# Weights behind the second quarter of x, unit 0's k operands on ScalarE's queue, and the best two experts in two halves

## The chip, the cores and the metric

One core of one Trainium2 chip runs the kernel in one launch. The metric is the device time of an execution in microseconds. The engines are TensorE (PE), VectorE (DVE), ScalarE (ACT), GpSimd (POOL) and SyncE (SP); SP only issues transfers, ScalarE and GpSimd issue some beside their work.

## The reference

```python
x = L0_attn_x                                  # (2, 1024, 256), float32
xn = _layernorm(x, axis=-1)
x = x + attn(xn, Wq, bq, Wk, bk, Wv, bv, Wo, bo) + ffn(xn, Wr, Wg, Wu, Wd)
# attn: 16 heads of 16, causal softmax(q k / 4) v, then Wo and bo
# ffn: 8 experts, the best 2 of xn @ Wr for each token, softmax over the two logits,
#      out += w_e * ((clip(silu(xn @ Wg[e]), -7, 7) * (xn @ Wu[e])) @ Wd[e])
```

## The kernel before

The 2048 tokens are 16 tiles of 128 rows. x comes in four quarters of four tiles, each one transfer on SP's queue (`load_x`). VectorE takes the statistics of a quarter ("stats"), GpSimd the inverse deviation ("rstd"), VectorE normalises ("ln"), TensorE transposes ("xnt", two blocks for a quarter) and ScalarE copies the result from PSUM. ScalarE begins by issuing the weights in six transfers (`load_weights`): wqk, bqk, wvr, bv, wo and bo, 1.16 MB together.

Q and K are made for eight heads at a time in blocks of 512 tokens ("qk1" and "qk2", the two halves of a contraction over 256). Each result is cut into three bfloat16 parts: ScalarE writes the first ("hi") and second ("mid"), VectorE the rest between ("resid"), GpSimd the third ("lo"). SP stores the parts to a tensor in HBM, three transfers for a pair of Q and K blocks (`store`), and loads them again in the order in which attention wants them (`load`): attention goes in eight units of four heads of one batch, and a unit's operands `packq` and `packk` have 96 rows (six products of the parts times 16) in two halves of 512 tokens. Each half of an operand comes in three transfers, of 48, 32 and 16 rows. A load waits until the store of its half has landed (`qk_out`).

For each unit TensorE first makes the scores row by row ("nat", 48 chunks, lines 1238 to 1247), and VectorE takes the row maxima ("max", lines 975 to 988). The negated maxima go as three more rows into `packq` ("negate", "neg"). Then TensorE makes the scores again, transposed ("s"), ScalarE takes the exponential ("exp"), GpSimd masks the diagonal ("mask"), and TensorE weighs v ("pv"). v and the router's logits come of one product for each of the 16 tiles ("v", lines 1193 to 1203), which ScalarE copies to `v` and `lg`.

The experts' part starts from `lg`: `best_two` finds the eight largest logits of every row, one instruction for a tile, `where_best` their indices, `one_hot` turns the best two into a 0/1 table `hots`. From it TensorE counts ("route"), VectorE gives each token its place ("place", "rows", "tiles"), TensorE makes the list ("list"), and 39 tiles of gathered tokens pass through the experts.

The order of the work on every engine is made when the kernel is built, by a list scheduler (`Planner`, `make_plan`). Each job has an engine, a length, the jobs that it follows and a due time; at each step the job is taken that can start first, and of jobs that can start together on an engine the one with the smaller due time. Transfers share one modelled rate, in the order in which they are issued. The engines then execute their lists strictly in order (`walk`) and wait on semaphores. v has the due times 10000 + 600t, the first chunks of unit 0 have 5000, and the products of the first four Q and K blocks 6, 7, 16 and 17; the transposes of quarter q have 10q. No more than two v blocks are held in PSUM at a time in the plan (`ROOM`).

The functions that the change touches, with the lines of the profile:

Of the kernel before, what the change touches and what calls it, by code (L numbers as in the profile page):

```python
# [28 lines left out]
ALU = mybir.AluOpType  # L29
# [125 lines left out]
class Planner:  # L155
# [100 lines left out]
def make_plan():  # L256
# [20 lines left out]
    for n, (ns, due) in enumerate(((1100, -30), (2000, 30), (1800, 31))):  # L277
        job("POOL", ("const", n), ns, due=due)
    job("SP", ("ones",), 500, [("POOL", ("const", 1))], due=2000, lag=2000, size=73728)
    job("ACT", ("weights",), 3200, due=-50, lag=2000, size=1.2e6)  # L280
    for q in range(4):
        job("SP", ("x", q), 500, lag=2000, due=-10, size=524288)
        job("DVE", ("stats", q), 1900, [("SP", ("x", q))], due=10 * q)
# [30 lines left out]
    def dve(stage, ns, after, due, frees=None):  # L314
        job("DVE", stage, ns, after, due, frees=frees)

    dve(("top",), 1200, [("ACT", ("v", NT - 1))], 60000)
    dve(("topi",), 2300, [("DVE", ("top",))], 60001)
    job("ACT", ("gates",), 216, [("DVE", ("topi",))], 60001)
    dve(("hot",), 1000, [("DVE", ("topi",))], 60002)  # L320
    pe(("route",), 1400, [("DVE", ("hot",))], 100, takes=("route",), mode="b")
    dve(("place",), 3700, [("PE", ("route",))], 60003, frees=("route",))
    for k in range(2):
        dve(("rows", k), 2300, [("DVE", ("place",))], 60004)
# [11 lines left out]
    for u in range(UNITS):  # L336
        b, g = divmod(u, G)
        for c in range(2):
            after = [("SP", ("store", 4 * b + 2 * (g // 2) + c))]
            if u >= SLOTS:  # L340
                after += [("PE", ("s", NS * (u - SLOTS + 1) - 1, UH - 1))]
            due = 8 + 10 * c if u == 0 else 60000 + c if u == 1 else nat_due(u, 0) - 30000 + c
            for r in range(len(RUNS)):
                job("SP", ("load", u, c, r), 900, after, due, lag=2500 if u else 4500, size=131072)

    for u in range(UNITS):
        for m in range(NCH):
            width, due = chunk_width(m), nat_due(u, m)
            after = [("SP", ("load", u, int(m >= EARLY), len(RUNS) - 1))]
            pe(("nat", u, m), width / 2.4 + 2, after, due, ("nat", u, m), "b")  # L350
            dve(("max", u, m), width * 1.04 + 72, [("PE", ("nat", u, m))], due, ("nat", u, m))
    for x, (u, c0, c1) in enumerate(NEGS):
# [111 lines left out]
def build(nc, x_d, wqk_d, wvr_d, bqk_d, bv_d, wo_d, bo_d, wexp_d, out_d):  # L464
    with ExitStack() as ctx:
# [181 lines left out]
        def span_rows(q):  # L647
            return slice(4 * q, 4 * q + 4)
# [5 lines left out]
        def _(sp):  # L654
# [19 lines left out]
            def load(u, c, r):  # L674

                b, g = divmod(u, G)
                grp, h0 = divmod(UH * g, H // 2)
                if u >= SLOTS:
                    wait_filled(sp, ("s", NS * (u - SLOTS + 1) - 1, UH - 1))
                sp.wait_ge(qk_out[c], 16 * PARTS * (2 * b + grp + 1))  # L680
                row, *first, length = RUNS[r]
                for op, pack in enumerate((packq, packk)):
                    src = qk_d[op, grp, first[op]:first[op] + length, :, h0:h0 + UH, T * b + BANK * c:T * b + BANK * (c + 1)]
                    sp.dma_start(pack[row:row + HD * length, u % SLOTS, c, :, :],
                                 src.rearrange("r d h t -> (r d) h t")).then_inc(pack_in[u % SLOTS][c], 16)
# [135 lines left out]
        @block.scalar  # L821
        def _(act):
            def load_weights():
                act.dma_start(wqk[:, :, :, :], wqk_d).then_inc(wqk_in, 16)
                act.dma_start(bqk[:, :, :], bqk_d).then_inc(wqk_in, 16)
                act.dma_start(wvr[:, :, :], wvr_d).then_inc(wvr_in, 16)
                act.dma_start(bv[:, :], bv_d).then_inc(wvr_in, 16)
                act.dma_start(wo[:, :, :], wo_d).then_inc(wo_in, 16)
                act.dma_start(bo[:, :], bo_d.partition_broadcast(P)).then_inc(wo_in, 16)

            def store_xn(q):
                act.wait_ge(xn_ready, 4 * (q + 1))
                act.dma_start(xn_d[P * 4 * q:P * 4 * (q + 1), :].rearrange("(t p) d -> p t d", p=P),
                             xn[:, span_rows(q), :]).then_inc(xn_out, 16)

            def copy_xnt(q, c):
                bank = wait_filled(act, ("xnt", q, c))
# [81 lines left out]
            walk("ACT", {"weights": load_weights, "ln": store_xn, "xnt": copy_xnt, "v": copy_v, "hi": qk_hi_part, "mid": qk_mid_part, "gates": gates, "exp": exps,  # L919
                         "y": copy_y, "yt": copy_yt, "half_yt": copy_yt_half, "xgt": copy_xgt, "tanh": silu_gate, "yo": copy_yo})  # L920


# [1 line left out]
        def _(dve):  # L924
# [119 lines left out]
                    dve.wait_ge(residual_ready, t + 1)  # L1044
                dve.tensor_tensor(x[:, t, :], psum[:, bank, 0:D], x[:, t, :], ALU.add).then_inc(freed[bank], 1)

            def best_two():

                wait_freed(dve, ("v", NT - 1))
                for t in range(NT):  # L1050
                    ins = dve.max(top[:, t, :], lg[:, t, :])
                ins.then_inc(top_ready, 1)

            def where_best():
                dve.wait_ge(top_ready, 1)
                for t in range(NT):
                    ins = dve.max_index(topi[:, t, :], top[:, t, :], lg[:, t, :])
                dve.tensor_tensor(dl[:, :], top[:, :, 1], top[:, :, 0], ALU.subtract).then_inc(gate_logit, 1)
                chain(route_step, ins)

            def one_hot():
                chain(route_step, dve.tensor_copy(topf[:, :, :], topi[:, :, 0:2]))
                dve.wait_ge(consts, 3)
                for k in range(2):
                    ins = dve.tensor_tensor(hot[:, k, :, :], iota8[:, :].unsqueeze(1).to_broadcast([P, NT, E]),
                                            topf[:, :, k:k + 1].to_broadcast([P, NT, E]), ALU.is_equal)
                chain(route_step, ins)
                dve.tensor_tensor(hots[:, :, :], hot[:, 0, :, :], hot[:, 1, :, :], ALU.add).then_inc(hots_ready, 1)

            def place_slots():  # L1070

# [86 lines left out]
        def _(pe):  # L1158
# [45 lines left out]

            def route():

                pe.wait_ge(hots_ready, 1)
                bank, full = wait_room(pe, ("route",))
                pe.matmul(psum[:, bank, 0:P], lower[:, :], hots[:, :, :], start=True, stop=False, skip_group_check=True)
                for t in range(NT - 1):  # L1210
# [197 lines left out]
```

## Time and profile before

| | |
|---|---|
| median of 3 runs | 447.82 us (446.0 to 447.9) |
| the profiled execution | 449.27 us |
| its span, first to last instruction | 447.5 us |
| busy: TensorE, VectorE, ScalarE, GpSimd | 95%, 71%, 53%, 43% |
| mean granted clock of TensorE | 0.985 |

The profile is one execution. A group of instructions is shown with its line, its tile, its count and its time; the bracket at a line's end is how long the engine stood idle before it and what ended that time. The granted clock is 1.00 at TensorE's full speed (2.4 GHz) and 0.50 at its lower level (1.2 GHz). "q1" is SP's queue of transfers and "q10" ScalarE's.

### The profile page before, as it was taken

To read this page: it belongs to the slowest core of one execution; us is meant where nothing else is said; L and a number is where in the kernel's file an instruction comes from. 1 tells how busy PE (TensorE), PEld (TensorE's weight loads), DVE (VectorE), ACT (ScalarE), POOL (GpSimd) and SP (SyncE) were. 2 spreads that over 40 slices of the span, in tenths; PEclk is the share of its full clock that TensorE was granted. 3 is DMA by queue.
4 is the path that set the end of the run, shared out by engine and by line. 5 is a ranking of instruction groups with operands and counts; after the bars stand their busy time and mean duration, and the time that the engine had idled before them with its cause. 6 is when DMAs were issued, how large, how long until landed. Compare 5 with 4: busy or idle time off the path is not lost.

```text
span 447.5 us, 8423 instructions
## 1 busy us (share of the span) xinstructions
PE 423.1 (95%) x2851; PEld 256.0 (57%) x2851; DVE 318.0 (71%) x1015; ACT 237.6 (53%) x551; POOL 194.2 (43%) x223
## 2 busy tenths in 40 slices
PE   7899897789789999999999998999999999999996
PEld 7586242334576346467666685665846667675333
DVE  3935999999889768854766644769376886891396
ACT  1463165575124775744753545445575453575992
POOL 4330035438357236447846187224763256411510
PEclk9899799999989999999999999999999999999999
DMA  8169629347966229333985079505794244210492
GB/s 266 35 179 237 198 96 236 97 137 274 256 189 205 72 47 270 110 105 112 251 231 185 5 243 233 211 25 175 200 274 151 85 150 141 101 25 4 160 309 97
DMA packets 40373, 71.34 MB, mean 159 GB/s; under 512 B 5893, under 2 KB 30598, under 8 KB 40332
## 3 DMA queue, kind: packets, MB, share of 16 engines
q0 software_dynamic: 9360, 39.99, 28.0%
q1 hardware_dynamic: 27996, 27.54, 24.8%
q10 hardware_dynamic: 2976, 3.29, 2.4%
q8 instruction: 23, 0.38, 0.4%
q14 instruction: 18, 0.15, 0.1%
HBM read 55.85 MB, written 15.60 MB: 160 GB/s over the span
## 4 chain that ended last, share of the span: by engine, by line
PE 65%; DVE 10%; DMA 8%; ACT 6%; POOL 6%; issue 6%; POOLq 0%; SPq 0%; ACTq 0%; DVEq 0%
PE psum L1285 12%; PE psum L1342 12%; PE psum L1246 11%; PE psum L1265 9%; PE psum L1351 6%; DMA xg<-xn_rows,token 5%; ACT probs L876 5%; PE psum L1201 3%; DVE psum L984 3%; PE psum L1325 2%; PE psum L1177 2%; POOL probs L814 2%; DMA x<-in_x 2%; PE psum L1332 2%; PE psum L1294 1%
## 5 line engine op out<-in xcount | busy, mean ns | idle before, releaser
L876 ACT ACTIVATE probs<-psum 128x512 f32<-128x512 f32 (+1 forms) x320 | 151.6, 579 | 33.7 <-PE psum L1265 33.2
L984 DVE CUSTOM_DVE_ANT_0 psum<-psum,maskrow 128x128 f32<-128x128 f32 (+3 forms) x256 | 121.6, 506 | 32.4 <-PE psum L1246 32.4
L987 DVE TENSOR_REDUCE mxa<-psum 128x1 f32<-128x512 f32 x128 | 87.8, 686 | 16.0 <-PE psum L1246 15.8
L1246 PE MATMUL psum<-packk,packq 96*128 96x512 bf16 (+3 forms) x384 | 95.4, 332 | 1.7 <-DVE mxa L987 0.6
L1265 PE MATMUL psum<-packq,packk 99*128 99x512 bf16 (+3 forms) x384 | 90.3, 327 | 2.7 <-DVE resid L956 1.5
L1285 PE MATMUL psum<-probs,v 128*32 128x512 f32 (+3 forms) x768 | 74.4, 493 | 3.1 <-POOL probs L814 2.9
L1246 PEld LDWEIGHTS psum<-packk,packq 96*128 96x128 bf16 x384 | 35.1, 98 | 51.2 <-issue 16.7
L1265 PEld LDWEIGHTS psum<-packq,packk 99*128 99x128 bf16 x384 | 32.9, 97 | 45.8 <-issue 14.0
L814 POOL TENSOR_SCALAR_AFFINE_SELECT probs<-probs 128x512 f32<-128x512 f32 (+1 forms) x48 | 38.4, 801 | 46.9 <-ACT probs L876 46.8
L799 POOL DMA_INDIRECT expert_rows<-yo,slots x39 | 39.4, 1011 | 27.8 <-ACT yo L917 17.3
L781 POOL DMA_INDIRECT xg<-xn_rows,token x39 | 37.8, 968 | 30.9 <-PE psum L1332 21.6
L911 ACT ACTIVATE tanh<-psum 128x256 f32<-128x256 f32 x39 | 15.0, 384 | 64.3 <-PE psum L1342 62.3
L1342 PE MATMUL psum<-xgt,wexp 128*128 128x128 f32 x384 | 48.3, 281 | 0.3
L1342 PEld LDWEIGHTS psum<-xgt,wexp 128*128 128x128 f32 x384 | 46.9, 197 | 2.6 <-issue 1.8
L793 POOL DMA_INDIRECT wexp<-in_wexp,wrow x24 | 23.2, 967 | 55.9 <-PE psum L1351 46.0
L1144 DVE SCALAR_TENSOR_TENSOR tanh<-tanh,psum 128x256 f32<-128x256 f32 x39 | 16.3, 419 | 38.4 <-ACT tanh L911 38.0
L767 POOL TENSOR_TENSOR stage<-resid,stage 128x512 bf16<-128x512 f32 x16 | 20.9, 1313 | 49.0 <-ACT stage L854 48.9
L1285 PEld LDWEIGHTS psum<-probs,v 128*32 128x32 f32 x768 | 19.4, 108 | 33.2 <-issue 26.7
L1177 PE MATMUL psum<-xnt,wqk 128*128 128x512 f32 x64 | 33.4, 636 | 1.0 <-DVE negt L1011 0.7
L917 ACT ACTIVATE yo<-psum 128x256 f32<-128x256 f32 x39 | 15.1, 387 | 33.5 <-PE psum L1351 30.5
L1342 PE MATMUL psum<-xgt,xnt 128*128 128x128 f32 x240 | 29.4, 276 | 0.0
L1342 PEld LDWEIGHTS psum<-xgt,xnt 128*128 128x128 f32 x240 | 28.3, 192 | 2.0 <-issue 1.6
(127 smaller groups left out, 482.2 us busy)
## 6 DMA issues: line engine op xcount, KB each, us to landing
qk_parts<-stage SPq DMA_DIRECT2D x24, 256.0 KB, 2.7
stage<-expert_rows SPq DMA_DIRECT2D x16, 256.0 KB, 4.8
packq<-qk_parts SPq DMA_DIRECT2D x16, 192.0 KB, 5.0
packk<-qk_parts SPq DMA_DIRECT2D x16, 192.0 KB, 6.5
x<-in_x SPq DMA_DIRECT2D x4, 512.0 KB, 9.0
packq<-qk_parts SPq DMA_DIRECT2D x16, 128.0 KB, 6.4
packk<-qk_parts SPq DMA_DIRECT2D x16, 128.0 KB, 7.5
xn_rows<-probs ACTq DMA_DIRECT2D x4, 512.0 KB, 11.6
```

The lines of the kernel that those rows point to most:

```text
L781: pool.indirect_dma_start(out=xg[:, i % 2, :], out_offset=None, in_=xn_d, in_offset=bass.IndirectOffsetOnAxis(ap=token[:, i:i + 1], axis=0))\
L799: pool.indirect_dma_start(out=z_d, out_offset=bass.IndirectOffsetOnAxis(ap=slots[:, i:i + 1], axis=0), in_=yo[:, i % 2, :], in_offset=None ...
L814: pool.affine_select(out=cols, in_=cols, compare_op=ALU.is_ge, fill=0.0, base=0, pattern=pattern, channel_multiplier=-1).then_inc(probs_ma ...
L876: act.activation(probs[:, g % RING, h, 0:width], psum[:, bank, 0:width], ACT.Exp, scale=SCALE)\
L984: ins = dve.tensor_tensor_reduce(out=chunk, in0=chunk, in1=maskrow[:, BANK - width:], scale=1.0, scalar=NEG, op0=ALU.add, op1=ALU.max, acc ...
L987: ins = dve.tensor_reduce(into, chunk, op=ALU.max, axis=AX.X)
L1177: return pe.matmul(psum[:, bank, :], wqk[:, op, c, P * grp:P * (grp + 1)], xnt_moe[:, c, cols], start=c == 0, stop=c == DC - 1)
L1246: pe.matmul(psum[:, bank, 0:width], packq[0:MAXROW, u % SLOTS, i // HALF, h, P * (i % HALF):P * (i % HALF + 1)], packk[0:MAXROW, u % SLOTS ...
L1265: ins = pe.matmul(psum[:, bank, at:at + width], packk[0:KROWS, u % SLOTS, j // HALF, h, P * (j % HALF):P * (j % HALF + 1)], packq[0:KROWS, ...
L1285: ins = pe.matmul(psum[32 * h:32 * h + 32, bank, t0:BANK], v[:, TB * b + j, at:at + 32], probs[:, g % RING, h, begin:begin + width], start ...
L1342: ins = pe.matmul(psum[:, bank, P * m:P * (m + 1)], wexp[i % WSLOTS][:, at:at + P], xgt[:, i % 2, c, :], start=c == 0, stop=c == DC - 1)
L1351: ins = pe.matmul(psum[:, bank, 0:D], hid[:, i % 2, P * c:P * (c + 1)], wexp[i % WSLOTS][:, at:at + D], start=c == 0, stop=c == DC - 1)
```

## The change

ScalarE's weights wait for the second quarter of x to land, and the planner is told of it. The loads of unit 0 are split: SP loads `packq` alone and ScalarE loads `packk` by a new function; the other units stay as they were. The search for the best two experts runs in two halves of eight tiles, the first of which depends on the first eight v tiles alone and is due at 26 to 28, beside the front's other work; the second half and all that follows keep their due times. TensorE's "route" waits for both.

```diff
-    job("ACT", ("weights",), 3200, due=-50, lag=2000, size=1.2e6)
     for q in range(4):
         job("SP", ("x", q), 500, lag=2000, due=-10, size=524288)
+    job("ACT", ("weights",), 3200, [("SP", ("x", 1))], due=-50, lag=2000, size=1.2e6)
...
-    dve(("top",), 1200, [("ACT", ("v", NT - 1))], 60000)
-    dve(("topi",), 2300, [("DVE", ("top",))], 60001)
-    job("ACT", ("gates",), 216, [("DVE", ("topi",))], 60001)
-    dve(("hot",), 1000, [("DVE", ("topi",))], 60002)
-    pe(("route",), 1400, [("DVE", ("hot",))], 100, takes=("route",), mode="b")
+    for r in range(2):
+        dve(("top", r), 620, [("ACT", ("v", TB * (r + 1) - 1))], 60000 if r else 26)
+        dve(("topi", r), 1180, [("DVE", ("top", r))], 60001 if r else 27)
+        dve(("hot", r), 520, [("DVE", ("topi", r))], 60002 if r else 28)
+    job("ACT", ("gates",), 216, [("DVE", ("topi", 1))], 60001)
+    pe(("route",), 1400, [("DVE", ("hot", 1))], 100, takes=("route",), mode="b")
...
-                job("SP", ("load", u, c, r), 900, after, due, lag=2500 if u else 4500, size=131072)
+                job("SP", ("load", u, c, r), 900 if u else 480, after, due, lag=2500 if u else 4500, size=131072)
+                if u == 0:
+                    job("ACT", ("load", u, c, r), 480, after, due, lag=4500, size=131072)
...
-                for op, pack in enumerate((packq, packk)):
+                for op, pack in enumerate((packq, packk) if u else (packq,)):
...
             def load_weights():
+                act.wait_ge(x_in[1], 16)
...
+            def load_first_k(u, c, r):
+                act.wait_ge(qk_out[c], 16 * PARTS)
+                row, _, first, length = RUNS[r]
+                act.dma_start(packk[row:row + HD * length, 0, c, :, :],
+                              qk_d[1, 0, first:first + length, :, 0:UH, BANK * c:BANK * (c + 1)].rearrange("r d h t -> (r d) h t"))\
+                    .then_inc(pack_in[0][c], 16)
...
-            def best_two():
-                wait_freed(dve, ("v", NT - 1))
-                for t in range(NT):
+            def best_two(r):
+                wait_freed(dve, ("v", TB * (r + 1) - 1))
+                for t in range(TB * r, TB * (r + 1)):
                     ins = dve.max(top[:, t, :], lg[:, t, :])
...
-                pe.wait_ge(hots_ready, 1)
+                pe.wait_ge(hots_ready, 2)
```

`where_best` and `one_hot` take the half `r` in the same way: eight index searches each, then the copy, the two comparisons and the sum over that half's columns.

## Rows read from the trace of the kernel before

**Rows 1.** The page's busy times: us, share of the span, instructions.
```profile
PE 423.1 (95%) x2851; PEld 256.0 (57%) x2851; DVE 318.0 (71%) x1015; ACT 237.6 (53%) x551; POOL 194.2 (43%) x223
```

**Rows 2.** Stretches: us, busy time and count by engine, granted clock, DMA share, GB/s.
```profile
28.90:38.50 9.60, 9.60 (x47) 8.06 (x46) 0.06 (x2) 4.42 (x20) 0.00 (x0) 1.00 1.08 210
...
46.90:60.00 13.10, 11.02 (x28) 4.11 (x29) 12.04 (x38) 2.80 (x5) 1.74 (x2) 0.74 0.34 107
60.00:95.00 35.00, 28.85 (x150) 11.39 (x152) 33.88 (x98) 22.39 (x44) 16.79 (x14) 1.00 0.67 170
...
150.00:400.00 250.00, 247.33 (x1782) 156.19 (x1779) 171.15 (x551) 137.80 (x324) 121.19 (x132) 1.00 0.52 149
```

**Rows 3.** Timeline of VectorE to 40 us: start, length, line, tile, count, idle time before.
```profile
6.59 1.41 DVE L937 BATCH_NORM_STATS2 stats<-x 128x6 f32<-128x256 f32 x4 [5.02 <-DMA x<-in_x]
...
9.26 1.41 DVE L937 BATCH_NORM_STATS2 stats<-x 128x6 f32<-128x256 f32 x4 [0.64 <-DMA x<-in_x]
...
11.19 2.83 DVE L947 TENSOR_SCALAR probs<-x,mv,rstd 128x256 f32<-128x256 f32 x8
...
38.47 0.30 DVE L984 CUSTOM_DVE_ANT_0 psum<-psum,maskrow 128x128 f32<-128x128 f32 x1 [9.54 <-PE psum L1246]
```

**Rows 4.** Timeline of TensorE to 40 us, in the same columns.
```profile
2.01 8.77 PE L1162 MATMUL psum<-ident 128*128 128x128 f32 x60 [2.01 <-POOLq L756]
...
12.71 3.41 PE L1170 MATMUL psum<-ident,probs 128*128 128x128 f32 x16 [1.93 <-DVE probs L947]
15.91 3.83 PE L1177 MATMUL psum<-xnt,wqk 128*128 128x512 f32 x8
...
23.91 1.91 PE L1170 MATMUL psum<-ident,probs 128*128 128x128 f32 x16
...
28.30 9.95 PE L1201 MATMUL psum<-wvr,xnt 128*128 128x264 f32 x44
38.09 0.76 PE L1246 MATMUL psum<-packk,packq 96*128 96x128 bf16 x5
```

**Rows 5.** One microsecond of the stretches behind TensorE's idle time.
```profile
13.00:14.00 1.00, 1.00 (x8) 1.00 (x5) 1.00 (x5) 0.40 (x1) 0.00 (x0) 0.50 0.11 12
```

**Rows 6.** Timeline of ScalarE and its issues ("ACTq") to 24 us.
```profile
0.78 0.44 ACTq L824 DMA_DIRECT2D wqk<-in_wqk  x1
...
4.38 1.28 ACT L838 ACT_TABLE_LOAD   x1 [4.38 <-issue]
```

**Rows 7.** Transfers: issuing queue, count, KB each, us from issue to landing.
```profile
wqk<-in_wqk ACTq DMA_DIRECT2D x1, 512.0 KB, 4.6
...
bo<-in_bo ACTq DMA_DIRECT2D x1, 128.0 KB, 7.4
```

**Rows 8.** SP's issues from the timeline, and transfers' time to landing.
```profile
24.11 5.47 SPq L671 DMA_DIRECT2D qk_parts<-stage  x6
...
32.41 0.43 SPq L684 DMA_DIRECT2D packk<-qk_parts  x1
...
packk<-qk_parts SPq DMA_DIRECT2D x1, 64.0 KB, 5.1
...
qk_parts<-stage SPq DMA_DIRECT2D x24, 256.0 KB, 2.7
```

**Rows 9.** SP's queue in 33:35, then in 41:43: packets, MB, share of 16 engines.
```profile
q1 hardware_dynamic: 375, 0.34, 114.4%
...
q1 hardware_dynamic: 323, 0.31, 44.6%
```

**Rows 10.** Chain of waits, in order of time: start, us, what.
```profile
43.32 1.04 DVE top L1051 x16
...
71.33 2.18 DVE topi L1057 x17
...
75.71 0.65 DVE topf L1062
...
76.38 1.83 DVE hot L1065 x2
```

More of the change, by code:

```diff
@@ L279, in make_plan @@
     job("SP", ("ones",), 500, [("POOL", ("const", 1))], due=2000, lag=2000, size=73728)
-    job("ACT", ("weights",), 3200, due=-50, lag=2000, size=1.2e6)
     for q in range(4):
         job("SP", ("x", q), 500, lag=2000, due=-10, size=524288)
+    job("ACT", ("weights",), 3200, [("SP", ("x", 1))], due=-50, lag=2000, size=1.2e6)
+    for q in range(4):
         job("DVE", ("stats", q), 1900, [("SP", ("x", q))], due=10 * q)
@@ L349, in make_plan @@
             after = [("SP", ("load", u, int(m >= EARLY), len(RUNS) - 1))]
+            if u == 0:
+                after += [("ACT", ("load", u, int(m >= EARLY), len(RUNS) - 1))]
             pe(("nat", u, m), width / 2.4 + 2, after, due, ("nat", u, m), "b")
@@ L917, in copy_yo @@
                 act.mul(yo[:, i % 2, :], psum[:, bank, 0:D], 0.5).then_inc(freed[bank], 1)
-            walk("ACT", {"weights": load_weights, "ln": store_xn, "xnt": copy_xnt, "v": copy_v, "hi": qk_hi_part, "mid": qk_mid_part, "gates": gates, "exp": exps,
+            walk("ACT", {"weights": load_weights, "load": load_first_k, "ln": store_xn, "xnt": copy_xnt, "v": copy_v, "hi": qk_hi_part, "mid": qk_mid_part, "gates": gates, "exp": exps,
                          "y": copy_y, "yt": copy_yt, "half_yt": copy_yt_half, "xgt": copy_xgt, "tanh": silu_gate, "yo": copy_yo})
@@ L1045, in add_projection, with where_best, one_hot @@
                 dve.tensor_tensor(x[:, t, :], psum[:, bank, 0:D], x[:, t, :], ALU.add).then_inc(freed[bank], 1)
-            def best_two():
-                wait_freed(dve, ("v", NT - 1))
-                for t in range(NT):
+            def best_two(r):
+                wait_freed(dve, ("v", TB * (r + 1) - 1))
+                for t in range(TB * r, TB * (r + 1)):
                     ins = dve.max(top[:, t, :], lg[:, t, :])
                 ins.then_inc(top_ready, 1)
-            def where_best():
-                dve.wait_ge(top_ready, 1)
-                for t in range(NT):
+            def where_best(r):
+                dve.wait_ge(top_ready, r + 1)
+                for t in range(TB * r, TB * (r + 1)):
                     ins = dve.max_index(topi[:, t, :], top[:, t, :], lg[:, t, :])
-                dve.tensor_tensor(dl[:, :], top[:, :, 1], top[:, :, 0], ALU.subtract).then_inc(gate_logit, 1)
+                if r:
+                    dve.tensor_tensor(dl[:, :], top[:, :, 1], top[:, :, 0], ALU.subtract).then_inc(gate_logit, 1)
                 chain(route_step, ins)
-            def one_hot():
-                chain(route_step, dve.tensor_copy(topf[:, :, :], topi[:, :, 0:2]))
+            def one_hot(r):
+                rows = slice(TB * r, TB * (r + 1))
+                chain(route_step, dve.tensor_copy(topf[:, rows, :], topi[:, rows, 0:2]))
                 dve.wait_ge(consts, 3)
                 for k in range(2):
-                    ins = dve.tensor_tensor(hot[:, k, :, :], iota8[:, :].unsqueeze(1).to_broadcast([P, NT, E]),
-                                            topf[:, :, k:k + 1].to_broadcast([P, NT, E]), ALU.is_equal)
+                    ins = dve.tensor_tensor(hot[:, k, rows, :], iota8[:, :].unsqueeze(1).to_broadcast([P, TB, E]),
+                                            topf[:, rows, k:k + 1].to_broadcast([P, TB, E]), ALU.is_equal)
                 chain(route_step, ins)
-                dve.tensor_tensor(hots[:, :, :], hot[:, 0, :, :], hot[:, 1, :, :], ALU.add).then_inc(hots_ready, 1)
+                dve.tensor_tensor(hots[:, rows, :], hot[:, 0, rows, :], hot[:, 1, rows, :], ALU.add).then_inc(hots_ready, 1)
             def place_slots():
```

## The prediction

> **What bounds the kernel now.** I read the page's busy shares first, then the sums over stretches, then the timelines of the first 40 us engine by engine, then the transfers. TensorE is busy for 423.1 of 447.5 us [rows 1], so the time is TensorE's work plus 24 us in which it stands idle. The stretches say where [rows 2]: from 150 to 400 us it is busy for 247.3 of 250, so nothing is to be had there but by starting earlier. In 28.9 to 38.5 it is full too, while VectorE does 0.06 of 9.6 us; from 46.9 VectorE is the full one (12.0 of 13.1, then 33.9 of 35 us up to 95) and TensorE idles 2.1 and 6.2 us. So the front has three stages: TensorE waits for data, then VectorE waits for TensorE, then TensorE waits for VectorE. The change touches all three.
>
> In the first stage, x's first quarter lands at 6.59 and the second at 9.26, by the VectorE rows that wait for them [rows 3]. TensorE's warm-up ends at 2.01 + 8.77 = 10.78, it then idles 1.93 us, and the 16 transposes of the first two quarters take 3.41 us where the same 16 later take 1.91 [rows 4]: after the idle time the granted clock is 0.50, the 1.2 GHz level [rows 5]. The first Q and K products start at 15.91.
>
> **The weights' issue is moved.** ScalarE now waits for x's second quarter and then issues six transfers, 1.16 MB. Before, it issued them from 0.78 until its table load at 4.38 [rows 6], beside x. The two queues shared the DMA engines about evenly: 512 KB of x landed at 6.6, 512 KB of wqk at 0.78 + 4.6 = 5.4 [rows 3, 6, 7]. With x alone, the second quarter's time above a start of about 1.9 us (an estimate; the first issue alone ends at 0.78 + 0.44) is between half of the 7.4 that it took, which gives 5.6, and little less than before, say 7.5. I take 6.2, as the last transfers of a queue trail its mean, and 4.8 for the first quarter. VectorE then does statistics 0 and 1 in 2.03 us each (6.59 to 8.62) to 8.9, then eight normalisations in 2.83 to 11.7 [rows 3]. TensorE's warm-up still ends at 10.8; the first quarter's transposes follow at once and the second's at 11.8, each half of 1.91. They end at 12.8, with no idle time to lower the clock. That is 15.91 - 12.8 = 3.1 us earlier: 1.9 of idle time and 1.5 of half clock, less small gaps.
>
> This needs the weights by 12.8. Issued at 6.2, wqk takes 4.6 beside other traffic [rows 7], so 10.8; with the slowest weight's 7.4 it is 13.6, and from 7.5 it is 14.9. I take 10.8, since it has x's last two quarters in front of it for half its way only. ScalarE is held until 6.2, issues for 3.6 us to 9.8 and loads its table (1.28) to 11.1 [rows 6]; its first copy is due at 11.3, so the issue costs nothing while x lands before 6.4, and 1 us if x lands at 7.5.
>
> Next comes VectorE: statistics 2 and 3 (2.03 each) and the third normalisation (1.42) end at 17.1. By the planner's due times the third quarter's transposes stand behind the products of the first (due 6 and 7 against 20), which are done at 12.8 + 3.6 = 16.4. So I give 0.7 back there. The first chunk of unit 0's row maxima, which VectorE takes up at 38.47, follows TensorE's order: it starts on TensorE at 38.09 behind fourteen v products [rows 4]. It comes 3.1 - 0.7 = **2.4 us earlier**. The ends: 3.3 (no stall, and the half clock wholly saved) and 0.9 later than that choice, 1.5, where one more v product (44 matmuls for 11 products in 9.95 us: 0.9 each) [rows 4] is put ahead of the chunk. With weights late it is nothing.
>
> **The first k operands go by ScalarE's queue.** SP's twelve issues for unit 0 become six, the six others go to ScalarE. Behind SP's loads stand only unit 1's loads and later ones. Each issue is some 0.43 us [rows 8], so the first half's last operand is issued 3 x 0.43 = 1.3 us sooner; before, it landed at 32.41 + 5.1 = 37.5, 0.6 ahead of its first use at 38.09. The stores ahead of it move with the products by 2.2 to 3.1 us, so it lands by about 34.5 even if its transfer gains nothing, and TensorE gets there at 38.09 - 2.4 = 35.7. So I cost it at **nothing**: the v products hide it. ScalarE pays 6 x 0.43 = 2.6 us of issue in a stretch where it is busy 4.4 of 9.6 [rows 2]. Without that cover, each microsecond of late operands is one of TensorE's.
>
> How far could it gain? In 33 to 35 us the queue of loads had the DMA engines to itself, and 375 packets took 114.4% of the engines' time; in 41 to 43, beside ScalarE's queue, 323 packets of loads took 44.6% [rows 9]. The second queue left the loads' own pace where it was, 160 to 190 packets a microsecond. The Trainium skill (DMA: Bandwidth & Descriptors, "Issuing engines are not separate DMA queues") says that issuing from several engines saves only issue time, since all run on the same 16 DMA engines; the trace agrees so far as these two rows go. By that rule the operands come 1.3 us sooner at most by this edit; were it wrong and two queues doubled the pace, the first half's time behind the last store (issued by 24.11 + 5.47 = 29.6 and landed some 2.3 later, so 37.5 - 31.9 = 5.6) [rows 8] would be 2.8.
>
> **The best two experts in halves.** The sixteen top-8 searches took 1.04 us, sixteen index searches 2.18, the widening copy 0.65 and the comparisons 1.83 [rows 10], all in the stretches where VectorE is full. The first half can run when the first eight v tiles are copied, due 26 to 28 against VectorE's next work, the maxima: in VectorE's 9.54 us of waiting [rows 3]. Moved out of the full stretch: 0.52 + 1.09 + about 1.2 = 2.8; the smaller second instructions keep their fixed part, 0.2 estimated, so 2.6. The first half costs nothing as long as it lies in the wait, which even after the shift is over 6 us; if it came late, its cost would come before the maxima, and the gain is nil. TensorE idles 2.1 + 6.2 = 8.3 of the 48 us from 46.9 to 95, and the rest of the time it has other work to fill with, so I count half of it: **1.3 us** (ends 0 and 2.6). TensorE's routing step now waits for the second half alone, behind which nothing new queues.
>
> **Sum.** -2.4 + 0 - 1.3 = -3.7. The profiled execution took 449.27 (span 447.5 and 1.8 around it), 1.45 over the median, so 445.6 for it and 447.82 - 3.7 = **444.1 us** for the median. From 150 on TensorE is full, so the shift is carried to the end but for the changed order.
>
> **Rivals.**
> *Weights become the wait* (0.07). TensorE stands from 12.8 until wqk lands. The 1.93 us of idle time before cost 3.41 - 1.91 = 1.5 us in clock; a wait to 15.9 would do the same to the products, whose eight take 3.6 us at full clock, and give 1.8 us later than now; with the halves' 1.3 still gained, about 448.3. For it: the slow end above, 14.9; against it: wqk landed first of all, in 4.6.
> *ScalarE is held by its own loads* (0.13), the side on which it gets slower. ScalarE works in order; its load of k waits for the store of that half to land, and the copies of v, the next halves' roundings and so the second store stand behind it. A store is three issues of 0.43, and the last lands 2.7 after its own begins [rows 8], so 3.6 after the first. If the planner puts the two groups of loads where the stores have only just gone, ScalarE stands twice for up to 3.6, TensorE fills two banks of v (1.8 us of cover) and stops, with the clock down behind it: 2 x 3.6 - 1.8 + 1.5 = 6.9 against 3.7 gained, so 451.0. It decides from 2.0 us of wait at each load (2 x 2.0 - 0.3 = 3.7). Against it: ScalarE's list is made with the store's landing in it.
> *The gain is not carried* (0.25). The front starts earlier, but VectorE's stretch or the tail's order gives it back; only 0 to 2 of 3.7 are left, 446.5. For it: VectorE is full for 50 us behind the first maxima, and every engine's list is written anew.
> *Two queues do double the pace* (0.07). The first half lands at about 34.5 - 2.8 = 31.7, the planner has put the chunk in front of v products, and VectorE starts up to 6 us earlier: 2.4 becomes 5, with 1.3 that is 441.5. The row of 41 to 43 speaks against it.
>
> **How the numbers follow.** The forecast has 0.48 and its own range of 442 to 445.5. A measurement of this kernel can tell 0.5%, 2.2 us, from no change: forecast and fourth rival are faster by more (0.55, with a little of the third: 0.57). The third and half of the first are the same (0.26), the second and what the new order may cost besides are slower (0.17). For eight in ten: 440.5 at the low end, below the doubled pace; at the high end 449.8, which leaves out most of the held ScalarE.
>
> **What would show it.** Right: x's quarters land near 4.8 and 6.2; no idle time at 10.8 and a granted clock of 1.00 from 12 to 17; first Q and K products near 12.8; first maximum near 36; half of the searches ahead of it. Wrong: TensorE waiting for wqk; ScalarE idle ahead of a load; k's packets in both queues at the pace that one queue had does not refute me, a doubled pace does. If the first maximum is 2.4 us earlier and the end is not, the third rival is right.

## The result, and the profile after

The changed kernel took 455.23 us, the median of 10 runs (453.36 to 461.0), against 447.86 for the kernel before on the same chip: a ratio of 1.0155 with the interval [1.0114, 1.0196]. It is 7.4 us slower where I forecast 3.7 faster, and it lies outside my range. The profiled execution took 456.07 (span 454.1). Here and below, ratios and their intervals are of undisturbed runs alone, so one may differ from that of two medians.

The time is not lost in the long middle. Here are the stretches of after (PE, PEld, DVE, ACT and POOL busy, then granted clock, DMA share, GB/s), those that answer to [rows 2] first:

```profile
28.90:38.50 9.60, 9.60 (x42) 7.50 (x41) 3.21 (x30) 4.58 (x18) 2.27 (x2) 1.00 0.89 247
46.90:60.00 13.10, 11.02 (x37) 4.02 (x36) 13.00 (x46) 4.29 (x7) 3.88 (x4) 1.00 1.02 338
60.00:75.00 15.00, 13.88 (x33) 4.41 (x34) 14.05 (x41) 3.56 (x7) 1.80 (x2) 0.54 0.61 106
60.00:95.00 35.00, 30.83 (x125) 11.19 (x125) 32.63 (x100) 16.82 (x33) 11.64 (x10) 0.80 0.46 113
150.00:400.00 250.00, 245.77 (x1787) 153.52 (x1787) 167.44 (x540) 138.61 (x324) 125.03 (x138) 1.00 0.54 155
400.00:456.00 56.00, 49.43 (x361) 25.81 (x359) 31.74 (x80) 36.57 (x87) 12.34 (x14) 1.00 0.37 119
```

And two stretches of before that [rows 2] does not have:

```profile
60.00:75.00 15.00, 13.63 (x50) 5.15 (x49) 14.79 (x67) 9.46 (x18) 5.84 (x6) 1.00 0.80 181
400.00:456.00 56.00, 42.77 (x317) 20.92 (x315) 25.81 (x62) 33.01 (x78) 10.21 (x12) 1.00 0.35 115
```

From 150 to 400 TensorE works as much as before (245.8 against 247.3 us). What differs is how much it still has to do at 400: 49.43 - 42.77 = 6.7 us more, nearly the whole loss. So the kernel comes late to 150, and the cause lies in front of it. One place shows at once: from 60 to 75 TensorE is as busy as before, but at a granted clock of 0.54 where before had 1.00, and it does 33 matmuls instead of 50.

The next place is the first 20 us. TensorE's timeline of after (start, busy time, operation, in brackets the idle time before it and what ended it), which answers to [rows 4]:

```profile
2.00 8.54 PE L1179 MATMUL psum<-ident 128*128 128x128 f32 x60 [2.00 <-POOLq L762]
10.38 1.91 PE L1187 MATMUL psum<-ident,probs 128*128 128x128 f32 x16
14.80 5.51 PE L1218 MATMUL psum<-wvr,xnt 128*128 128x264 f32 x16 [2.51 <-DMA bv<-in_bv]
20.15 3.60 PE L1194 MATMUL psum<-xnt,wqk 128*128 128x512 f32 x8
...
42.89 0.49 PE L1263 MATMUL psum<-packk,packq 96*128 96x128 bf16 x3
```

VectorE's timeline, which answers to [rows 3]:

```profile
4.39 1.41 DVE L952 BATCH_NORM_STATS2 stats<-x 128x6 f32<-128x256 f32 x4 [2.81 <-DMA x<-in_x]
6.32 1.40 DVE L952 BATCH_NORM_STATS2 stats<-x 128x6 f32<-128x256 f32 x4
8.25 2.83 DVE L962 TENSOR_SCALAR probs<-x,mv,rstd 128x256 f32<-128x256 f32 x8
...
34.99 0.64 DVE L1066 MAX8 top<-lg 128x8 f32<-128x8 f32 x8 [2.95 <-ACT lg L877]
45.61 0.64 DVE L1066 MAX8 top<-lg 128x8 f32<-128x8 f32 x8 [5.26 <-ACT lg L877]
46.17 0.28 DVE L999 CUSTOM_DVE_ANT_0 psum<-psum,maskrow 128x128 f32<-128x128 f32 x1
```

And the weights' transfers of the first 14 us (KB, us from issue to landing), which answer to [rows 7]:

```profile
wqk<-in_wqk ACTq DMA_DIRECT2D x1, 512.0 KB, 4.7
wvr<-in_wvr ACTq DMA_DIRECT2D x1, 264.0 KB, 4.1
bqk<-in_bqk ACTq DMA_DIRECT2D x1, 2.0 KB, 7.8
bv<-in_bv ACTq DMA_DIRECT2D x1, 1.0 KB, 6.6
```

Read together: x comes early, as forecast (first statistics at 4.39, the second quarter's right behind them), the transposes follow the warm-up without idle time, and wqk has landed at 5.86 + 4.7 = 10.6. But TensorE doesn't go on with Q and K. Four v products (sixteen matmuls) stand in front of them in its new list. They wait 2.51 us for the 1 KB bias `bv`, and behind that idle time the granted clock falls to 0.50 (16 to 19 us): they take 5.51 us, where sixteen take 3.6 at full clock (44 in 9.95, [rows 4]). The first Q and K products start at 20.15 instead of 15.91 [rows 4], and the first row maximum at 46.17 instead of 38.47 [rows 3]. Of these 7.7 us, 4.2 are there at the products, and the first chunk on TensorE is 4.8 late (42.89 against 38.09, [rows 4]). The other 2.9 are VectorE's: in the new list the second half of the top-8 search (45.61) stands ahead of the first maximum, and it waits for `lg`. ScalarE's timeline shows why `lg` is late:

```profile
41.75 3.34 ACTq L840 DMA_DIRECT2D xn_rows<-probs  x1
45.13 0.37 ACT L876 COPY v<-psum 128x256 f32<-128x256 f32 x1 [3.35 <-issue]
```

The copies of the last v tile stand behind a store whose issue alone holds ScalarE for 3.34 us. In before the longest of these issues took 2.00.

### The profile page after: what moved, and what is told of

It is laid out like the page before. It is cut to its first block, busy times and chain, and to the rows that moved or that the text cites. A ratio compares the mean times of both kernels' runs of the same rounds, so it can differ in the third digit from the quotient of the medians.

```text
span 454.1 us, 8429 instructions
## 1 busy us (share of the span) xinstructions
PE 427.4 (94%) x2851; PEld 254.2 (56%) x2851; DVE 316.2 (70%) x1019; ACT 237.0 (52%) x551; POOL 194.5 (43%) x223
## 4 chain that ended last, share of the span: by engine, by line
PE 68%; DVE 11%; POOL 5%; ACT 5%; DMA 5%; issue 4%; ACTq 1%; POOLq 0%; SPq 0%; DVEq 0%
PE psum L1302 13%; PE psum L1359 12%; PE psum L1263 12%; PE psum L1282 10%; PE psum L1368 7%; ACT probs L891 5%; DVE psum L999 4%; PE psum L1218 3%; PE psum L1194 3%; DVE mxa L1002 2%; PE psum L1342 2%; DMA xg<-xn_rows,token 2%; POOL probs L820 2%; PE psum L1349 2%; PE psum L1311 1%
## 5 line engine op out<-in xcount | busy, mean ns | idle before, releaser
L1263 PE MATMUL psum<-packk,packq 96*128 96x512 bf16 (+3 forms) x384 | 98.4, 338 | 2.9 <-DVE mxa L1002 0.8
L1002 DVE TENSOR_REDUCE mxa<-psum 128x1 f32<-128x512 f32 x128 | 87.7, 685 | 12.3 <-PE psum L1263 12.1
L1282 PE MATMUL psum<-packq,packk 99*128 99x512 bf16 (+3 forms) x384 | 91.9, 331 | 3.0 <-DVE resid L971 1.1
L1302 PE MATMUL psum<-probs,v 128*32 128x512 f32 (+3 forms) x768 | 76.1, 502 | 5.2 <-POOL probs L820 4.5
L1359 PE MATMUL psum<-xgt,wexp 128*128 128x128 f32 x384 | 46.7, 276 | 0.1
L1359 PEld LDWEIGHTS psum<-xgt,wexp 128*128 128x128 f32 x384 | 45.6, 192 | 1.7 <-issue 0.6
L1194 PE MATMUL psum<-xnt,wqk 128*128 128x512 f32 x64 | 32.2, 615 | 1.0 <-ACT lg L877 1.0
```

Source lines behind the costliest of these rows:

```text
L1002: ins = dve.tensor_reduce(into, chunk, op=ALU.max, axis=AX.X)
L1194: return pe.matmul(psum[:, bank, :], wqk[:, op, c, P * grp:P * (grp + 1)], xnt_moe[:, c, cols], start=c == 0, stop=c == DC - 1)
L1263: pe.matmul(psum[:, bank, 0:width], packq[0:MAXROW, u % SLOTS, i // HALF, h, P * (i % HALF):P * (i % HALF + 1)], packk[0:MAXROW, u % SLOTS ...
L1282: ins = pe.matmul(psum[:, bank, at:at + width], packk[0:KROWS, u % SLOTS, j // HALF, h, P * (j % HALF):P * (j % HALF + 1)], packq[0:KROWS, ...
L1302: ins = pe.matmul(psum[32 * h:32 * h + 32, bank, t0:BANK], v[:, TB * b + j, at:at + 32], probs[:, g % RING, h, begin:begin + width], start ...
L1359: ins = pe.matmul(psum[:, bank, P * m:P * (m + 1)], wexp[i % WSLOTS][:, at:at + P], xgt[:, i % 2, c, :], start=c == 0, stop=c == DC - 1)
```

## Experiments: the weights

In what follows "before's lists" means that no engine's order is changed. All ratios are against the kernel before.

**The wait alone, before's lists.** One line in `load_weights`; the planner is told nothing.

```diff
             def load_weights():
+                act.wait_ge(x_in[1], 16)
```

> The kernel before with its lists unchanged; only ScalarE waits for x's second quarter before it issues the weights. Order theory (the loss is the four v products that the planner put ahead of the Q and K products): no v product stands in front, the Q and K products start at 12.5 to 13, 3 us earlier than before's 15.91, and the time is 444 to 446. Landing theory (TensorE waits for the small bias transfer bqk, which landed at 14.1 in the changed kernel, whatever the order): TensorE idles from 12.2 to 14.1, the clock falls, the products start at 14.2 and the first two blocks end near 19.7 as before; the time is 447 to 449.

Measured: 447.58, ratio 0.9996 [0.9964, 1.0028]. TensorE:

```profile
14.36 3.70 PE L1178 MATMUL psum<-xnt,wqk 128*128 128x512 f32 x8 [1.75 <-DMA bqk<-in_bqk]
```

The first Q and K products come 1.6 us sooner than in the trace of before, not 3.1: after the transposes TensorE stands 1.75 us for the 2 KB bias `bqk`, which takes 7.4 us to land while wqk, issued ahead of it, takes 4.9. Moving the transfers is not what costs 7 us.

Nor is the 1.6 us a sure gain, for the trace of before is a late one. Two of the runs below execute before's lists and change nothing in the first 27 us. The first of them (the doubled chunks on the kernel before) has this front:

```profile
11.98 1.07 PE L1170 MATMUL psum<-ident,probs 128*128 128x128 f32 x8 [1.50 <-DVE probs L947]
13.35 1.09 PE L1170 MATMUL psum<-ident,probs 128*128 128x128 f32 x8 [0.30 <-DVE probs L947]
14.28 3.60 PE L1177 MATMUL psum<-xnt,wqk 128*128 128x512 f32 x8
```

```profile
36.60 0.30 DVE L984 CUSTOM_DVE_ANT_0 psum<-psum,maskrow 128x128 f32<-128x128 f32 x1 [9.54 <-PE psum L1247]
```

Here the transposes run at a granted clock of 1.00 behind 1.50 us of idle time. The other (the loads put in by hand) keeps 1.00 even behind 2.57 us and has its products at 14.95 and its first maximum at 37.27. So before pays the half clock in some executions only, and against these two the wait alone (14.36, first maximum at 36.78) has gained next to nothing, which fits its 447.58. Every front in this document is read from one execution, and comparisons of less than about 2 us between fronts are to be read with that in mind.

**The biases first.** `bqk` and `bv` are issued ahead of the wait, wqk and wvr behind it; on before's lists, and on after's.

> The same, with the two small transfers bqk and bv issued ahead of the wait. Landing theory: wqk's own landing at about 10.6 is now what counts, no idle time at 12.2, Q and K products from 12.3 at full clock, the first chunk about 3.5 us earlier than 38.09, 444 to 445. Order theory alone: no different from the run without this edit.

> The changed kernel with its lists unchanged and bqk and bv issued ahead of the wait. Landing theory: the v products no longer wait for bv (14.75) but start at 12.2 with full clock, the Q and K products start at 15.8 instead of 20.15, and of the 7 us that were lost 4 to 5 come back: 449 to 451. Order theory alone: the v products still stand in front, but if it is their place and not their wait that costs, the Q and K products start 3.6 us behind the transposes in any case and the time stays above 452.

Measured: 447.11, ratio 0.9984 [0.9950, 1.0018], and 455.08, ratio 1.0199 [1.0083, 1.0314]. TensorE on before's lists, then on after's:

```profile
14.24 5.40 PE L1178 MATMUL psum<-xnt,wqk 128*128 128x512 f32 x8 [1.93 <-DMA wqk<-in_wqk]
```

```profile
15.21 3.83 PE L1218 MATMUL psum<-wvr,xnt 128*128 128x264 f32 x16 [2.46 <-DMA wvr<-in_wvr]
```

A miss. The bias now lands in 1.7 us, but wqk takes 8.2, and the first products start about where they did (14.24 against 14.36, and 15.21 against 14.80). Whatever is issued first, something is missing until 14 to 15 us. On after's lists the v products ran at full clock this time and Q and K began at 18.87 instead of 20.15; the time did not follow.

**What holds the weights until 14 us.** Beside x and the weights runs one more transfer, SP's spreading of ones (72 KB into three partitions of `packk`). Here SP holds it until the weights have landed.

```diff
                 sp.wait_ge(consts, 2)
+                sp.wait_ge(wvr_in, 32)
+                sp.wait_ge(wqk_in, 32)
                 sp.dma_start(packk[MAXROW:KROWS, :, :, :, :].rearrange("p s c h t -> p (s c h t)")
...
```

> Before's lists, weights behind the second quarter of x, and the transfer that spreads the ones held until the weights have landed. If that transfer's many small packets are what the bias (7.4 us) trails behind, the bias lands near wqk, at 11 to 12, and the first Q and K products start near 12.8 instead of 14.36; if x's last two quarters are, it stays near 14.0.

> Before's lists with the weights behind the second quarter of x and the ones' transfer behind the weights, timed: its first maximum was at about 34.3 against 38.5 of before. If the shift of the front is carried (as my prediction had it: microsecond for microsecond from 150 us on), 447.5 - 4 = 443.5; if it is not carried, 446.5 to 447.5.

Measured: 445.1 in one run, then 445.62 as the median of 12 runs, ratio 0.9950 [0.9924, 0.9976]. The timed kernel's first products, and its bias:

```profile
11.37 1.91 PE L1173 MATMUL psum<-ident,probs 128*128 128x128 f32 x16
13.22 3.67 PE L1180 MATMUL psum<-xnt,wqk 128*128 128x512 f32 x8
```

```profile
bqk<-in_bqk ACTq DMA_DIRECT2D x1, 2.0 KB, 5.1
```

The wait for the weights is gone (the single run had the products at 12.07; the two differ in when the warm-up ends). So it was the ones' transfer that the last of the weights trailed behind. The first maximum is at 35.62, 2.9 us sooner than in the trace of before and 1.0 to 1.7 sooner than in the two executions above. The median is 2.2 lower (1.1 to 3.4 by the interval), so here a gain of the front reaches the end.

**The weights' part alone, and with v behind the weights.** The first is the weights' hunk of the change on the kernel before. In the second, and in the whole change with the same line, the planner is also told that v needs the weights; until then its job for v depended on `xnt` alone.

```diff
-([("DVE", ("v_ones",))] if t == 0 else [])
+([("DVE", ("v_ones",)), ("ACT", ("weights",))] if t == 0 else [])
```

> The kernel before with the weights' part of the change alone, in code and planner. Order theory (the planner, which does not know that v needs weights, puts four v products ahead of the first Q and K products; Q and K start at 19 to 20 instead of 15.9): it carries most of the loss, 452 to 456. If it is the other two parts that cost: 446 to 449.

> The kernel before with the weights' part alone, and the planner told that the first v product follows the weights. Order theory: the v products stand behind the Q and K products again, and of the 5.4 us that the weights' part alone cost nearly all comes back: 446 to 449. If it stays at 452 or more, it is any new order that costs, not the four v products.

> The changed kernel with one more edge in the planner: the first v product follows the weights. Order theory: the Q and K products come first again and start at 12.5 to 14.2, 6 us earlier than 20.15; 446 to 449. Landing theory: the products wait for bqk until 14.1 and run at the lower clock until about 17.5, so part of it is lost: 448 to 451. If k on ScalarE's queue or the halves cost by themselves, it stays above 452.

Measured: the part alone 452.95, ratio 1.0123 [1.0067, 1.0179]; with the dependency 447.37, 0.9979 [0.9943, 1.0014]; the whole change with the dependency 450.48, 1.0042 [1.0003, 1.0082]. TensorE of the part alone, then of the whole change with the dependency:

```profile
14.73 3.83 PE L1203 MATMUL psum<-wvr,xnt 128*128 128x264 f32 x16 [1.61 <-DMA bv<-in_bv]
18.39 3.60 PE L1179 MATMUL psum<-xnt,wqk 128*128 128x512 f32 x8
```

```profile
13.78 3.70 PE L1194 MATMUL psum<-xnt,wqk 128*128 128x512 f32 x8 [1.67 <-DMA bqk<-in_bqk]
```

This is the largest cause, and the intervals are clear of each other: a missing dependency let the planner put four v products in front of Q and K as soon as the weights were listed later. Stating it gives back 452.95 - 447.37 = 5.6 us of the part alone and 455.23 - 450.48 = 4.8 of the whole (by the ratios 6.4 and 5.1).

**After's lists without the wait.** The weights are issued at once, as before; all lists are after's.

> The changed kernel with its lists unchanged, but ScalarE issues the weights at once, as before. The four v products no longer wait for weights; x's first quarters land at 6.6 and 9.2 again, so transposes end near 16, v near 19.5 and Q and K start there, as late as in the changed kernel. Order theory: 452 to 456, as changed. Landing theory (the wait for wvr and bv is the cost): 447 to 450.

Measured: 454.55, ratio 1.0165 [1.0120, 1.0210]. The first Q and K products are at 18.10, behind the same four v products, and from 60 to 75 the clock is low here too:

```profile
60.00:75.00 15.00, 14.24 (x38) 4.64 (x41) 13.92 (x42) 4.96 (x10) 1.80 (x2) 0.58 0.63 105
```

It is the order that costs, not the moment at which the weights arrive.

## Experiments: the first k operands

**The part alone; before's lists with the loads put in by hand; the planner's bytes halved.** The second takes the planner's result for the kernel before and inserts ScalarE's six loads where the part alone has them, behind the copies of v 2 and v 6. The third mends a count: the change books 131072 bytes for each of unit 0's loads on SP and again on ScalarE, though each now carries half.

```diff
 ORDER, BANK_OF, PLANNED = make_plan()
+for _v, _c in (2, 0), (6, 1):
+    _at = ORDER["ACT"].index(("v", _v)) + 1
+    ORDER["ACT"][_at:_at] = [("load", 0, _c, _r) for _r in range(len(RUNS))]
...
-job("SP", ("load", u, c, r), 900 if u else 480, after, due, lag=2500 if u else 4500, size=131072)
+job("SP", ("load", u, c, r), 900 if u else 480, after, due, lag=2500 if u else 4500, size=131072 if u else 65536)
...
-job("ACT", ("load", u, c, r), 480, after, due, lag=4500, size=131072)
+job("ACT", ("load", u, c, r), 480, after, due, lag=4500, size=65536)
```

> The kernel before with k of unit 0 on ScalarE's queue alone. Order theory: no change to be told, 446 to 449; ScalarE's issues lie in its idle time. Rival (ScalarE held by its loads, and by issues that wait behind them in its queue): the issues of the stores of xn take microseconds instead of 0.4, the copies of v behind them come late, VectorE waits for them; 449 to 452.

> Every list of before as it was; only the first k operands' six issues are put into ScalarE's list by hand, where the part alone had them (behind the copies of v 2 and v 6), and SP issues q alone. If the part's 3 us are ScalarE's own issues in front of its copies, it stays at 450 to 451, with ScalarE standing some 5 us there; if they are the new lists that the planner made, it comes back to 447.9, and I then read the part's price as the lists'. My prediction's 0 for the part means 447.9 as well.

> k's part alone, and the planner charges the two halves of a unit-0 load half the bytes each (65536) instead of the whole to both queues. The planner then puts the first chunk earlier among the v products (behind v 9 instead of v 12). If the part's loss is the planner's double count, 447 to 448.5, mean granted clock back to 0.988; if the doubled count is harmless, 450.7 again; if the operands land no earlier on the chip (one set of DMA engines), TensorE waits for k by some 1 to 2 us at the first chunk.

Measured: the part alone 450.67, ratio 1.0072 [1.0037, 1.0108]; by hand 448.02, 1.0018 [0.9983, 1.0053]; halved bytes 449.38, 1.0034 [1.0004, 1.0063]. What ScalarE waited for from 25 to 45 us (us in total, times, longest), in the part alone and by hand:

```profile
ACT v L873 <- issue: 5.7, 3, 2.4
```

```profile
ACT v L872 <- issue: 5.0, 2, 3.0
```

Both hold ScalarE some 5 us in front of copies of v, and only the part alone is clear of before (3.2 us by its ratio). So ScalarE's own issues, the rival that I feared, cost 0.8 us by the second ratio, within noise, and at most 2.4 by its interval. What is left is the lists that the planner makes for them. That is likely and not shown: the two intervals overlap by a little (1.0037 to 1.0053), and no trace here names the wait in the new lists that costs it. How much of it is the double count stays open too: with it mended the kernel is 1.3 us better than the part alone, but their intervals overlap, and in its trace TensorE waits for SP's half of the operands, with the first chunk planned earlier:

```profile
37.31 0.84 PE L1258 MATMUL psum<-packk,packq 96*128 96x128 bf16 x5 [1.91 <-DMA packq<-qk_parts]
```

Do two queues move the operands faster? From 27 to 42 us the two hardware queues moved 3162 packets in the trace of before and 4000 with the loads by hand. Most of this is the earlier front: the kernel before with doubled chunks, whose loads all go by SP and whose first maximum is at 36.60, moved 3708 in the same window. Against that one it is 8% more. My rival of a doubled pace is refuted, and the pace is near what it was.

## Experiments: the halves, and the clock

**The halves alone.**

> The kernel before with the best two experts in halves alone. My step: 2.6 us of VectorE's work leave its full stretch and 1.3 of it reach the end, 446 to 447. Rival (TensorE has other work to fill with, and the second half of the searches still stands among the maxima): nothing, 447 to 449.

Measured: 450.83, ratio 1.0014 [0.9974, 1.0055], single runs from 444.87 to 455.42. The first half does lie in VectorE's idle time, as forecast:

```profile
DVE top L1052 <- ACT lg L863: 4.5, 1, 4.5
DVE psum L985 <- PE psum L1249: 2.4, 1, 2.4
```

It waits 4.5 us for `lg` and is done 2.4 us before the first maximum can start (36.94). Whether 1.3 us come of it, or a loss, these runs can't tell. They spread with the mean granted clock: 444.9 and 445.8 at 0.996, 455.4 at 0.970.

**Unit 0's later chunks multiplied twice**, which fills the thin stretch of after with TensorE work that nothing uses; the same on the kernel before, and there with 78 warm-up matmuls for 60.

```diff
-pe.matmul(psum[:, bank, 0:width], packq[0:MAXROW, ...], packk[0:MAXROW, ...], start=True, stop=True).then_inc(full, 1)
+for _ in range(2 if u == 0 and m >= EARLY else 1):
+    ins = pe.matmul(psum[:, bank, 0:width], packq[0:MAXROW, ...], packk[0:MAXROW, ...], start=True, stop=True)
+ins.then_inc(full, 1)
```

> The changed kernel with its lists unchanged; TensorE issues each of unit 0's chunks from the 17th on twice into the same bank (32 of them, the same numbers), so that it is less idle where VectorE sets the pace. Clock theory (the new lists leave a stretch at 60 to 73 us in which TensorE has thin work only, the granted clock falls to 0.50 there and stays down, and this is what the changed kernel loses: in the runs so far every kernel takes about 447 at a mean clock of 0.989 and 454 at 0.977): the clock stays at 1.00 in that stretch, the mean clock rises from 0.973 to about 0.983, and the time falls by 4 to 6, to 449 to 451. Order theory without the clock (the work is late, the clock only follows): the added 32 products cost up to 32 x 0.2 = 6 us where TensorE is full, nothing where it is idle: 455 to 459.

> The same doubling in the kernel before, whose clock is at 0.50 from 51 to 57. Clock theory: it stays up, mean clock 0.992 instead of 0.989, 1 to 2 us faster, 445.5 to 447. Without it: 447 to 450.

> The kernel before with the doubling and with 78 instead of 60 warm-up transposes, so that TensorE does not stand idle from 10.8 to 12.7. Clock theory: the first transposes run at full clock in every execution, 1.5 us earlier; 444 to 446. Otherwise as before_fill.

Measured: 452.64, ratio 1.0103 [1.0065, 1.0142]; 449.22, 1.0032 [1.0002, 1.0061]; 449.81, 1.0053 [1.0016, 1.0090]. The filled after:

```profile
60.00:75.00 15.00, 13.93 (x64) 5.04 (x64) 14.66 (x44) 5.50 (x11) 2.31 (x3) 1.00 0.63 106
```

The clock stays at 1.00 where after had 0.54, and after gets 2.6 us better, though the same doubling costs before 1.4. A second low stretch stays: from 95 to 110 us the clock is 0.82 (0.79 in after, 1.00 in before). The intervals of after and of the filled after overlap, so I call the price of the low clock from 60 to 75 likely, some 2 to 4 us, and not shown. The two on the kernel before missed what I expected: their clock is higher (0.992 to 0.996 in most runs) and they are slower. The mean clock goes with the times of one kernel's runs (one execution of the third took 697.59 us at 0.56), but does not order one kernel against another.

## Experiments: what the runs point to

**The change without k's part, with v behind the weights; then also the ones' transfer behind the weights.**

> The change without k's part, and with v behind the weights in the planner. If the parts add (weights part with that dependency -0.5 at the median, halves +0.6 to +3.0, whose spread went with the granted clock), it is at 447.5 to 450; if my prediction's two terms are right once the v products stand where they should (-2.4 and -1.3), 444.1; if a new list costs by itself what k's and the halves' did, 450 or more. First maximum near 36.1 as with the weights part alone.

> The version that the runs point to: weights behind the second quarter of x with v behind the weights, halves, k as before, and the ones' transfer behind the weights. First Q and K products near 12 (13.95 without the last edit) and first maximum near 33.6 (35.49). If an earlier front is carried once nothing is in its way, 443 to 445; if the clock and VectorE's full stretch give it back as so far, 446 to 447, like the same kernel without it (446.57).

Measured: 446.57, ratio 0.9983 [0.9946, 1.0021], and 444.89, ratio **0.9933 [0.9904, 0.9961]**: the second is faster than both kernels, by 0.7% against before. Its TensorE, its VectorE and the stretch that was thin in after:

```profile
11.57 1.91 PE L1177 MATMUL psum<-ident,probs 128*128 128x128 f32 x16
13.42 3.67 PE L1184 MATMUL psum<-xnt,wqk 128*128 128x512 f32 x8
```

```profile
30.77 0.64 DVE L1056 MAX8 top<-lg 128x8 f32<-128x8 f32 x8 [5.39 <-ACT lg L867]
...
34.96 0.30 DVE L989 CUSTOM_DVE_ANT_0 psum<-psum,maskrow 128x128 f32<-128x128 f32 x1 [1.49 <-PE psum L1253]
```

```profile
60.00:75.00 15.00, 13.18 (x74) 5.45 (x72) 14.55 (x56) 7.61 (x14) 6.31 (x6) 1.00 0.97 211
```

The first maximum is 3.5 us sooner than in the trace of before (1.6 and 2.3 sooner than in the two earlier fronts) and the time 2.9 lower. Holding the ones back gives 446.57 - 444.89 = 1.7 here and 447.58 - 445.62 = 2.0 on before's lists; in each pair the intervals overlap, and the size is sure only in so far as it came twice.

The loss can be split along these kernels, at the medians: stating v's dependency takes 4.8 off after, leaving k's part out another 450.48 - 446.57 = 3.9, and what is left of the change is 1.3 under before, within its interval: 4.8 + 3.9 - 1.3 = 7.4. By the ratios it is 5.1 + 2.6 - 0.8 = 6.9. A chain of differences closes whatever the causes are; its first step alone is clear of noise, while the intervals of the second (1.0042 and 0.9983) overlap.

## Why the prediction was wrong, step by step

- **x lands earlier: right.** 4.39 and about 5.84 against 4.8 and 6.2; no idle time ahead of the transposes, which run at full clock and end at 10.38 + 1.91 = 12.3 (forecast 12.8).
- **"3.1 us earlier: 1.9 of idle time and 1.5 of half clock": mis-sized.** Both numbers are of one execution. Two others with before's front had the transposes at full clock and the products at 14.28 and 14.95, so that a start at 12.8 would have been worth 1.5 to 2.2 us.
- **"This needs the weights by 12.8 ... so 10.8": the value chosen was wrong, an end of its range right.** wqk landed at 10.6, but the products also need the biases, for `bqk`, issued at 6.28, at 6.28 + 7.8 = 14.1. My end "with the slowest weight's 7.4 it is 13.6" was the one to take: a wait ends with its last transfer, and the last one was in the rows. The wait of 1.75 us took most of what this term was worth: with the wait alone the first maximum is at 36.78, where before's lists had 38.47, 36.60 and 37.27. What I hadn't in the sum at all is the ones' transfer, which was in no row that I read, and without which the step holds (products at 12.07 and 13.22).
- **TensorE's first Q and K products follow the transposes: the step that failed.** Forecast at 12.8, they came at 20.15. I took the order of the products from before's trace, and argued from due times only about the third quarter's transposes. Moving the weights' job in the planner changes what is ready when, and v, which depended on the weights in the kernel but not in the planner, went ahead. Stating the dependency gives back 4.8 of the 7.4 us.
- **k "at nothing": wrong by some 3.** It is 2.8 alone at the medians (3.2 by the ratio, whose interval is above 1); inside the change 3.9 or 2.6, not clear of noise. The reasons that I gave held: none of the first chunks of the part alone waits for operands, and ScalarE's issues are harmless or nearly so (448.02 by hand). The price is likely that of the new lists, for which I had no term; which wait in them costs it stays open.
- **"ScalarE is held by its own loads" (451.0): refuted as a price.** ScalarE stood for 5 us and TensorE lost nothing measurable with before's lists. In the changed kernel the two groups of loads held it 1.57 and 1.72 us, below the 2.0 from which I counted; what did hold it there was the issue of a store, 3.34 us.
- **The halves, 1.3: not resolved.** The first half lies in VectorE's idle time when the front is in order. In the changed kernel the second half stood ahead of the first maximum, and was one of the things that made it late.
- **"From 150 on TensorE is full, so the shift is carried": not contradicted, and not shown to the microsecond.** Against the trace of before, the wait alone, v behind the weights, the change without k's part, and the two kernels with the ones held back have fronts that are 1.7, 2.4, 3.0, 2.9 and 3.5 us earlier; by their ratios they gain 0.2, 0.9, 0.8, 2.2 and 3.0. The first three gains can't be told from 0, and the third is outside its interval (up to 2.4) if the 3.0 is taken whole. Against the two earlier executions of before's front the five are on average 0.2, 0.8, 1.4, 1.3 and 2.0 us earlier, and all five gains agree with that within their intervals. The late front of the changed kernel went to the end for the most part, but the low clock behind it may hold some of the 7.4.
- **The chances.** "What the new order may cost besides" shared 0.17 with another rival and had no price. Of the three parts, two moved the lists in ways that cost more than every term in my sum.

## What to carry to other kernels

Where a planner orders the engines, read its dependencies against the waits in the code before you move a job: what is missing in them is harmless only while the old order hides it. Price "every list is written anew" as a term of its own, and measure a part on the old lists first, with its instructions put in by hand; that tells the price of the work from the price of the order. Take the base of a forecast from more than one profiled execution: a half clock that one of them shows need not be there in the next. And the moment at which a group of transfers has landed is that of its last one, however small.

## What the runs showed of the hardware

- A 2 KB transfer issued behind 512 KB on the same queue landed later (7.8 us) than the 512 KB (4.7); issued first, it landed in 1.7 and the 512 KB took 8.2. They trailed a third transfer of 72 KB on SP's queue, into three partitions: with it held back the 2 KB took 5.1 and the 512 KB 4.5 (4.3 and 4.3 in a second execution).
- The same front of the same lists ran its transposes at a granted clock of 0.50 behind 1.93 us of idle time in one execution and at 1.00 behind 1.50 and 2.57 in two others: 3.41 us of TensorE for sixteen of them against about 2.15 for twice eight.
- Issuing one store from ScalarE took between 0.37 and 3.34 us of its time within one run, with its copies standing behind it.
- Runs of one kernel differ with the mean clock granted to TensorE: 442.5 to 443.3 us at 0.996 and 447.1 to 448.0 at 0.980 to 0.984 for the best version here.
